# Another order of the parts on the five engines of a one-layer language-model tower

### What is the reference?

```python
def reference(x, ...):                          # x: (32, 512) token ids
    h = _L0_tok_ref(x, ...)                     # hash of token pairs, gather of 128-wide rows, projection to 256
    h = h + _L0_attn_ref(_layernorm(h), ...)    # mLSTM, 8 heads, recurrent over the 512 positions
    h = h + _L0_ffn_ref(_layernorm(h), ...)     # sigmoid encoder, router (top 2 of 8 experts), decoder, norm
    return h                                    # (32, 512, 256)

# inside _L0_ffn_ref, per token
    spikes_enc = jax.nn.sigmoid(inputs_embeds @ enc_W + enc_b)            # 256 -> 512
    cont = flat @ s2c_W + s2c_b                                           # 512 -> 64
    logits = jnp.tanh(cont @ rW1 + rb1) @ rW2 + rb2
    topw, topi = jax.lax.top_k(jax.nn.softmax(logits, axis=-1), K)        # K = 2 of E = 8
    h = jax.nn.relu(jnp.einsum('nm,emh->enh', cont, We1) + be1[:, None, :])
    expert_out = jnp.einsum('enh,ehm->enm', h, We2) + be2[:, None, :]
    output_flat = jnp.einsum('enm,ne->nm', expert_out, gates)             # gates: normalised top 2
    spikes_moe = jax.nn.sigmoid(output_flat @ c2s_W + c2s_b)              # 64 -> 512
    decoded = jax.nn.sigmoid(spikes_moe @ dec_W + dec_b)                  # 512 -> 256
    return _layernorm(decoded, ln_g, ln_b)
```

### Which lines change?

Only the lists in `ORDER` differ; the parts themselves, their waits, the tiles and the depth of the pipeline stay. On TensorE `t_y1`, `x_sec0` to `x_sec3`, the `c_head`s, `x_exp10` to `x_exp15` and `f_enc` stand elsewhere; on VectorE among others `c_p0` and `c_u1` now stand ahead of `l_norm`, `l_sum` ahead of `x_exp10`, `x_exp14` and `x_exp15` behind `c_hm`, and `x_dec0` ahead of `h_m`; on ScalarE the `h_qbd`s, `h_og`, `h_k`, `c_hoT` and `x_dec0` change places; on GpSimd the masks of the chunks come ahead of `l_st`; on the DMA queue `c_dr` stands between the two `c_gw`.

```diff
--- before.py
+++ after.py
@@ -287,28 +287,28 @@
 
         ORDER = {
             "pe": order(
-                "x_exp0 x_exp1 t_y0 x_exp2 x_exp3 c_us0 x_sec0 x_sec1 t_y1 x_exp4 x_exp5 c_us1 x_exp6 x_exp7 c_int0 "
-                "c_head0 c_head1 x_sec2 x_exp8 x_exp9 c_us2 c_head2 x_sec3 x_exp10 x_exp11 c_us3 c_head3 c_head4 "
-                "c_head5 c_head6 c_head7 x_sec4 c_int1 c_head8 c_head9 c_head10 c_head11 c_head12 c_head13 c_head14 "
-                "c_head15 x_sec5 c_int2 c_head16 c_head17 c_head18 c_head19 c_head20 c_head21 c_head22 c_head23 "
-                "x_exp12 x_exp13 c_int3 c_head24 c_head25 c_head26 c_head27 c_head28 c_head29 c_head30 c_head31 h_eT "
-                "t_xnT x_exp14 x_exp15 h_proj0 f_enc0 f_enc1 h_proj1 f_enc2 f_enc3 h_proj2 f_s2c h_proj3 x_sec6 "
-                "f_route x_sec7 f_logit h_q x_c2s0 x_c2s1 x_c2s2 x_c2s3 f_gT h_gates x_dec0 h_k h_carry c_hoT h_back "
-                "x_dec1 h_ex h_sg"),
+                "x_exp0 x_exp1 t_y0 x_exp2 x_exp3 c_us0 t_y1 x_exp4 x_exp5 x_sec0 x_sec1 c_us1 x_exp6 x_exp7 x_sec2 "
+                "c_int0 c_head0 x_exp8 x_exp9 c_us2 x_sec3 c_head1 c_head2 c_head3 c_head4 c_head5 c_head6 c_head7 "
+                "x_exp10 x_exp11 c_us3 c_int1 c_head8 c_head9 c_head10 c_head11 c_head12 c_head13 c_head14 c_head15 "
+                "x_sec4 c_int2 c_head16 c_head17 c_head18 c_head19 c_head20 c_head21 c_head22 c_head23 x_sec5 c_int3 "
+                "c_head24 c_head25 c_head26 c_head27 c_head28 c_head29 c_head30 c_head31 h_eT x_exp12 x_exp13 t_xnT "
+                "h_proj0 x_exp14 x_exp15 h_proj1 f_enc0 f_enc1 f_enc2 f_enc3 h_proj2 f_s2c h_proj3 x_sec6 f_route "
+                "x_sec7 f_logit h_q x_c2s0 x_c2s1 x_c2s2 x_c2s3 f_gT h_gates x_dec0 h_k h_carry c_hoT h_back x_dec1 "
+                "h_ex h_sg"),
             "dve": order(
-                "x_exp0 x_exp1 l_st x_exp2 x_exp3 c_u0 l_norm c_u1 c_p0 x_exp4 x_exp5 x_exp6 c_u2 c_u3 x_exp7 c_p1 "
-                "x_exp8 x_exp9 c_u4 c_u5 c_p2 x_exp10 l_sum x_exp11 t_y0 t_y1 c_u6 t_st c_p3 t_xn x_exp12 x_exp13 "
-                "h_eT t_xnT0 t_xnT1 h_proj0 h_proj1 c_den x_exp14 c_hm x_exp15 h_proj2 f_s2c h_st h_proj3 x_out f_top "
-                "f_gate h_fi c_norm h_q f_gT h_F h_m h_dcin x_dec0 h_G h_ex c_hoT0 c_hoT1 x_dec1"),
+                "x_exp0 x_exp1 l_st x_exp2 x_exp3 c_u0 c_p0 c_u1 l_norm x_exp4 x_exp5 x_exp6 x_exp7 c_u2 c_p1 c_u3 "
+                "x_exp8 x_exp9 c_u4 c_u5 c_p2 l_sum x_exp10 t_y0 x_exp11 c_u6 t_y1 t_st c_p3 t_xn h_eT x_exp12 "
+                "x_exp13 t_xnT0 h_proj0 t_xnT1 c_den h_proj1 c_hm h_proj2 x_exp14 x_exp15 f_s2c h_st h_proj3 x_out "
+                "f_top f_gate h_fi h_q f_gT c_norm h_F x_dec0 h_m h_dcin h_G h_ex c_hoT0 c_hoT1 x_dec1"),
             "act": order(
-                "c_exp0 c_exp1 c_exp2 c_num0 c_num1 c_exp3 c_num2 c_num3 h_eT t_xnT0 t_xnT1 f_enc0 h_proj0 h_proj1 "
-                "f_enc1 f_enc2 f_enc3 h_proj2 h_proj3 f_route x_out f_top x_c2s0 x_c2s1 x_c2s2 x_c2s3 h_gates h_qbd0 "
-                "h_og h_k h_qbd1 c_hoT0 h_qbd2 h_dec c_hoT1 h_dc h_qbd3 h_ex x_dec0 x_dec1 h_sg"),
+                "c_exp0 c_exp1 c_exp2 c_num0 c_num1 c_exp3 c_num2 h_eT c_num3 t_xnT0 h_proj0 t_xnT1 f_enc0 f_enc1 "
+                "h_proj1 f_enc2 f_enc3 h_proj2 h_proj3 f_route x_out f_top x_c2s0 x_c2s1 x_c2s2 x_c2s3 h_gates h_og "
+                "h_qbd0 h_qbd1 c_hoT0 c_hoT1 h_dec x_dec0 h_dc h_qbd2 h_k h_ex x_dec1 h_qbd3 h_sg"),
             "pool": order(
-                "l_st c_mask0 c_mask1 c_bd1 c_qd c_mask2 l_gain c_bd2 c_bd3 c_bd4 c_bd5 c_mask3 c_bd6 c_bd7 t_st h_st "
-                "c_norm g_rows h_vh h_wv"),
+                "c_mask0 c_mask1 l_st c_qd c_bd1 c_mask2 l_gain c_bd2 c_bd3 c_mask3 c_bd4 c_bd5 c_bd6 c_bd7 t_st "
+                "c_norm h_st g_rows h_vh h_wv"),
             "sync": order(
-                "c_gw0 c_gw1 c_dr l_store f_gs f_gates h_gd h_dw"),
+                "c_gw0 c_dr c_gw1 l_store f_gs f_gates h_gd h_dw"),
         }
 
         def run_step(name, parts, b, u, half):
```

### What does the profiler show before the change?

One profiled execution on the slowest core, in us unless ns is written; L12 is line 12 of the kernel. 1 busy time (PEld: TensorE's weight loads), 2 busy tenths in 40 slices (PEclk: granted clock), 3 DMA queues, 4 the chain that ended last, 5 costly groups with the idle time before them and its releaser, 6 DMA issues.

```text
span 2146.6 us, 41934 instructions
## 1 busy us (share of the span) xinstructions
PE 2043.9 (95%) x14243; PEld 1376.6 (64%) x14243; DVE 1667.1 (78%) x4723; ACT 961.7 (45%) x2561; POOL 1060.1 (49%) x1166
## 2 busy tenths in 40 slices
PE   5689999999999999999999999999999999999985
PEld 3466766666666677667666666766766666677553
DVE  4556888878888887888878888888878888888754
ACT  2343544544454454445445444544544444454311
POOL 4443565455466545446644554565454456544312
PEclk7579999999999999999999999999999999999998
DMA  5101222211222221122222112222211222221101
GB/s 128 26 25 65 85 85 77 83 67 34 80 85 85 75 85 61 41 80 85 85 75 85 66 36 80 85 85 75 85 62 39 80 85 85 75 85 60 63 33 44
DMA packets 78277, 151.29 MB, mean 70 GB/s; under 512 B 11625, under 2 KB 62577, under 8 KB 73841
## 3 DMA queue, kind: packets, MB, share of 16 engines
q1 hardware_dynamic: 73968, 140.22, 20.6%
q0 software_dynamic: 4096, 8.40, 1.5%
HBM read 122.38 MB, written 26.21 MB: 69 GB/s over the span
## 4 chain that ended last, share of the span: by engine, by line
PE 75%; issue 6%; POOL 6%; DVE 4%; DMA 4%; ACT 4%; SPq 0%; POOLq 0%; DVEq 0%; ACTq 0%
PE Y L1312 9%; PE Y L1296 8%; PE X L273 6%; PE X L275 6%; PE X L274 6%; PE X L1256 5%; PE Y L1284 5%; PE X L1215 5%; PE Y L1285 4%; PE X L1232 4%; ACT hid L653 3%; PE X L1205 3%; PE X L1196 2%; DMA gd<-G 2%; POOL cbd L508 2%
## 5 line engine op out<-in xcount | busy, mean ns | idle before, releaser
L1029 DVE SCALAR_TENSOR_TENSOR hid<-Y,be1n,gb 128x512 f32<-128x512 f32 x512 | 368.5, 746 | 74.8 <-PE Y L1285 65.0
L610 ACT ACTIVATE W<-W,acol 128x64 f32<-128x64 f32 x1024 | 255.1, 334 | 259.7 <-POOL W L495 245.5
L461 POOL TENSOR_TENSOR rs<-vareps,mhalf 128x4 f32<-128x4 f32 x32 | 32.3, 1010 | 660.0 <-DVE vareps L787 660.0
L1296 PE MATMUL Y<-hid,we 128*64 128x512 f32 x1024 | 267.0, 610 | 3.0 <-DVE hid L1029 3.0
L1312 PE MATMUL Y<-decw,hid 128*128 128x256 f32 x1024 | 237.5, 385 | 5.0 <-ACT hid L653 1.5
L1284 PE MATMUL Y<-conth,we 128*128 128x512 f32 x512 | 234.0, 457 | 3.3 <-DVE z L1040 1.8
L1312 PEld LDWEIGHTS Y<-decw,hid 128*128 128x128 f32 x1024 | 189.4, 190 | 38.1 <-ACT hid L653 13.8
L1285 PE MATMUL Y<-contl,we 128*128 128x512 f32 x512 | 202.6, 396 | 0.0
L508 POOL TENSOR_TENSOR cbd<-cst,blockmask 128x264 f32<-128x264 f32 x224 | 192.5, 882 | 12.2 <-PE X L1205 9.1
L1215 PEld LDWEIGHTS X<-vh,W 128*64 128x64 f32 x4096 | 151.6, 142 | 48.4 <-issue 27.8
L617 ACT ACTIVATE num<-X 128x264 f32<-128x264 f32 x128 | 49.5, 386 | 279.0 <-PE X L1215 279.0
(11 more groups left out here) (239 smaller groups left out, 4615.5 us busy)
## 6 DMA issues: line engine op xcount, KB each, us to landing
gb<-gs SPq DMA_DIRECT2D x32, 2048.0 KB, 7.2
W<-gd SPq DMA_DIRECT2D x128, 256.0 KB, 3.8
out<-z SPq DMA_DIRECT2D x32, 512.0 KB, 2.9
gdec<-dec SPq DMA_DIRECT2D x32, 256.0 KB, 3.2
decT<-gdec SPq DMA_DIRECT2D x32, 256.0 KB, 4.2
e<-in_emb,idxs POOLq DMA_INDIRECT x128, 2.6
W<-in_we SPq DMA_DIRECT2D x2, 512.0 KB
gb<-in_wall SPq DMA_DIRECT2D x1, 784.0 KB
```

The lines of the kernel that those rows point to most:

```text
L610: ins = act.activation(W[:, c, h * L:(h + 1) * L], W[:, c, h * L:(h + 1) * L], ACT.Exp, bias=acol[:, c, h:h + 1], scale=-1.0)
L1029: dve.scalar_tensor_tensor(out=hid[:, ch % 4, :], in0=Y[ch % 2][:], scalar=be1n[:, ch:ch + 1], in1=gb[:, ch // 2, :], op0=ALU.max, op1=ALU ...
L1296: mm(Y[2][x:x + M, :], we2[:, ch, :], hid[:, ch % 4, :], start=ch == 1, stop=j == NCH // 2 - 1).then_inc(w2_t.sem, 1)
```

### How fast was the old version?

| | before |
|---|---|
| time, median of 3 runs (lowest to highest) | 2143.02 us (2140.3 to 2143.36) |
| time of the profiled execution | 2148.8 us |
| its span in the profile | 2146.6 us |
| PE (TensorE matmul) busy | 2043.9 us, 95% |
| DVE (VectorE) busy | 1667.1 us, 78% |
| POOL (GpSimd) busy | 1060.1 us, 49% |
| ACT (ScalarE) busy | 961.7 us, 45% |
| chain that ended last, by engine | PE 75%, issue 6%, POOL 6%, DVE 4%, DMA 4%, ACT 4% |

### What did the forecast say?

The prediction took TensorE to bound the kernel, so that only its idle time could be won. Its sum was 2143 us less 8 plus 3, about 2138 us, with a range of 2122 to 2152 us.

### What happened to the run time?

Change in run time: +1.4%.

| | before | after |
|---|---|---|
| time, median (lowest to highest) | 2141.77 us, 4 runs (2140.3 to 2143.36) | 2174.16 us, 4 runs (2167.31 to 2178.93) |
| time of the profiled execution | 2148.8 us | 2170.9 us |
| its span | 2146.6 us | 2168.8 us |
| PE busy | 2043.9 us | 2043.5 us |
| DVE busy | 1667.1 us | 1673.1 us |

The new order is slower: the ratio after to before is 1.0144, with a 95% interval of 1.0124 to 1.0164. Ratios here are estimated over all the runs of a pair, so they differ a little from the quotient of the two medians (1.0151). In the profile TensorE does the same work in 22.2 us more of span; the medians differ by 32.4 us, because the profiled execution of the kernel before (2148.8 us) was slower than its four timed runs and that of the kernel after was a little faster than its median.

A forecast was written before the change was run, and what follows sets the result against it.

The forecast's parts named there:

- the new order puts c_p0 and c_u1 ahead of l_norm: VectorE's order: counted towards removing most of c_us1's wait for c_p0, about 0.25 us a pass, 8 us over 32 passes.
- l_norm's 3.42 us: On VectorE: the time l_norm takes ahead of c_p0, given as the reason c_us1 waits 0.82 us.
- The gain: TensorE's c_us1 mostly stops waiting for VectorE's c_p0: 0.25 us a pass, 8 us over 32 passes.
- The 0.82 us: TensorE in mid-run: c_us1's wait for c_p0, the one wait of length the prediction saw there.
- c_us1 stands behind x_sec0 and x_sec1: TensorE's order: listed as part of the new order that removes most of c_us1's wait for c_p0.
- The loss: TensorE's last c_heads, about 1 us earlier, wait a little for c_p3: at most 0.1 us a pass, 3 us.
- The strongest way to slower, 2162 us: VectorE cannot follow; last c_heads wait about 0.6 us for c_p3 every pass, nothing won: 2143 + 19. Slower: chance 0.22.
- That TensorE bounds the kernel: In mid-run TensorE is busy 198.0 to 199.2 us of every 200, at the full granted clock.
- That a pass can win its idle time alone: Matmuls unchanged, so only TensorE's idle time can be won: about 0.5 us a pass, some 16 us over 32.
- That the other moves would bring nothing else: The whole order: the sum holds only 8 us won and 3 us lost, no term for further moves.
- Filling and emptying were left as they are: Pipeline's start and end: they hold the rest of the 103 us idle time; depth unchanged, so no change entered.

### Why was the prediction wrong?

The forecast was 2138 us (2122 to 2152), a little faster: 8 us won because TensorE's c_us1 would no longer wait for VectorE's c_p0, 3 us lost because the last c_heads would wait for c_p3. Measured were 2174.16 us against 2141.77 us, a ratio of 1.0144.

The parts that matter are c_p0, VectorE's product of the first 128 rows with W; l_norm, VectorE's scaling in the last norm; and the x_exps, an expert's first matmul on TensorE and its hid on VectorE.

The main cause of the loss is that c_qd, GpSimd's product of qT and decT, comes early: the transfer that brings decT is issued between the two halves of W, and GpSimd does c_qd ahead of c_bd1. With that alone put back the changed kernel took 2140.68 us, 0.9968 of the kernel before. Early, c_qd fills the gap on GpSimd in which l_norm could run alone on VectorE. l_norm then takes 2.94 us on average in place of 1.45 us, x_exp4 stands behind it on VectorE and starts 1.5 us later, and TensorE's x_exp6 waits for x_exp4: the x_exps waited 31.8 us over the run, where they waited 1.5 us before. The second condition is l_norm's new place, behind c_p0, which hangs on the landing of W: with l_norm put back ahead of c_p0, and l_st ahead of the masks, and c_qd left early, the ratio is 1.0040.

The steps of the prediction:

- The step that failed is "the new order puts c_p0 and c_u1 ahead of l_norm", entered as a gain without a price. VectorE does its list in order: with c_p0 in front, l_norm no longer fills the wait for W but comes after it, and x_exp4 after both. I did not follow the chain on to x_exp6, which lost 28.6 us over the run.
- The early c_qd and its transfer had no term in the sum, and they decide how long l_norm takes. I took l_norm's 3.42 us as its own length. The same operation on tiles of the same shape in t_xn takes 0.41 us an instruction, 1.4 us for four, and l_norm took 1.38 us where GpSimd was idle beside it. Put back, this term is worth the whole loss: 2174.16 to 2140.68 us.
- The gain, that the wait of c_us1 for c_p0 would go, 0.25 us a pass and 8 us in all, was mis-sized. Over the run the waits of a c_us for a c_p did fall from 9.9 to 0.8 us, but that this is near 8 us is luck: in mid-run they were 2.9 us, in 4 waits of c_us1, and the other 7.0 us lay in the filling of the pipeline, before any l_norm. The 0.82 us that stood for it came from an unusual pass, in which VectorE had already waited 2.21 us for the transfer of the gates. The prediction also lists as new that c_us1 stands behind x_sec0 and x_sec1; it did so before. What is new is that these two no longer stand ahead of x_exp4.
- The loss, that the last c_heads, moved ahead of x_exp12 and x_exp13, would wait a little for c_p3, did not show: the waits view of the changed kernel lists no wait of theirs. The strongest way to slower, 2162 us, was therefore sought at the wrong place.
- That TensorE bounds the kernel was right as to where the time is lost: TensorE idled 21.4 us more in mid-run, at a granted clock of 1.00. That a pass can win its idle time alone was not. Of the 13.2 us of idle time in mid-run before, the waits view lists only 4.2 us; the rest are gaps too short for it. And the two kernels that came out faster idle no less than the kernel before: their gain stands in TensorE's busy time, which fell from 2043.9 to 2029.6 us (c_qd and its transfer put back) and to 2033.0 us (l_norm and l_st put back as well).
- That the other moves would bring nothing else was too low: with l_norm, l_st, c_qd and its transfer all put back they are 0.5% faster than before (0.9951). The change without the early c_qd took 2140.68 us, near the forecast, but not by the way that was forecast.
- Filling and emptying were left as they are. The first x_exp came 6 us sooner and the last pass took 4 us longer, which nearly cancels.

What stays open: which of the other moves wins the 0.5% was not tried, and the transfer and the place of c_qd were put back together, not each alone. l_norm's new place is not free everywhere either: moved alone with the masks in the kernel before, with c_qd late, it cost 0.8% (2162.03 us).

### What carries over to other kernels?

An engine that works through a fixed list should do what is ready while it waits for a transfer: a part that hangs on a DMA, put one place further forward, makes everything behind it hang on that DMA, and the cost can show at another engine several parts later. Before a part is moved, ask what runs beside it: here four tensor_scalars of VectorE in SBUF took 1.38 us with GpSimd idle, 2.93 us beside three GpSimd instructions and 4.38 us beside four, so that an earlier GpSimd part cost more than it hurried. And a wait is to be counted over the steady passes before it is made a term: one timeline can show an unusual pass, and a total over the run can lie in its first passes.

### What did the runs show of the hardware?

l_norm is four tensor_scalar instructions of 128x256 fp32, SBUF to SBUF. The first row is one pass of the changed kernel, in which GpSimd does c_qd, c_bd1 and c_mask2 beside it; the second is one pass of the kernel with c_qd and its transfer put back, in which GpSimd is idle for most of that time (count: shortest/median/longest ns, first and last start):

```profile
L1059 DVE TENSOR_SCALAR z<-z,mvf,rs x4: 402/703/1358, 1117.2 to 1119.8; 128x256 f32<-128x256 f32 x4
```
```profile
L1059 DVE TENSOR_SCALAR z<-z,mvf,rs x4: 407/408/410, 1037.6 to 1038.6; 128x256 f32<-128x256 f32 x4
```

And the same operation of t_xn in the changed kernel, over the whole run:

```profile
L961 DVE TENSOR_SCALAR hm<-h,mv,rs x128: 404/407/414, 124.1 to 2081.7; 128x256 f32<-128x256 f32 x128
```

Beside GpSimd's tensor_tensor instructions an instruction of 0.41 us takes up to 1.36 us, about the length of one of GpSimd's (c_mask2 there 1.31 us). It is so over the whole run: of l_norm's 128 instructions in the changed kernel, the 41 with GpSimd idle have a median of 401 ns, and the 58 with GpSimd's tensor_tensors beside them for 90% of their time or more one of 721 ns. Not every VectorE instruction suffers: the x_exps' 128x512 hid instructions, which read one operand from PSUM and one from SBUF, have a median of 743 ns both with GpSimd idle (156 of them) and with its tensor_tensors beside them for 90% or more (251). Within that pass the two engines go in step: c_qd ends at 1117.65, c_bd1 at 1118.41 and c_mask2 at 1119.69 us, and l_norm's instructions end at 1117.81, 1118.56, 1119.84 and 1120.17 us, each of the first three about 0.15 us after one of GpSimd's. GpSimd's own instructions hardly lengthen: c_qd has a median of 1265 ns in the changed kernel, 1282 ns before, and 1318 ns with l_norm and l_st put back, where it runs beside l_norm throughout.

The Trainium skill, page "SBUF — State Buffer", section "Who interferes with whom", says that VectorE's copies and tensor_scalar, when they run in a two-port mode, and GpSimd contend for a pair of ports that one of them holds for a whole instruction while the other stands still. The trace agrees with that: 1.36 us beside GpSimd and 0.41 us alone, with ends that follow GpSimd's; in which mode l_norm ran, no run here shows.
